# Taking the ternarize transfers out of the barrier, and waiting for them at their users

**Profiler page.** The page is one execution under the profiler, slowest core; times in us unless marked ns, Lnnn a source line. Parts: engine busy times, 40 slices in busy tenths (PEclk is TensorE's granted clock), DMA queues, the critical chain, the costliest instruction groups (busy, mean ns, idle before and its releaser), DMA issues.

```text
span 18576.2 us, 120255 instructions; the slowest of 8 cores (18280.1 to 18576.2 us)
## 1 busy us (share of the span) xinstructions
PE 10644.5 (57%) x39884; PEld 3920.3 (21%) x39884; DVE 5036.7 (27%) x7592; ACT 5011.1 (27%) x6161; POOL 112.9 (1%) x215
## 2 busy tenths in 40 slices
PE   0000558968779688797796977961333333333457
PEld 0000222423324233232242332420000010000123
DVE  0022010010000000000001000002688888888821
ACT  0000125052160441613405225021233333323300
POOL 0001000000000000000000000000000000000000
PEclk9999878888889798897898888985555555555578
DMA  9942432323324233232232332431111011110132
GB/s 116 116 106 97 108 77 84 131 72 106 108 70 140 73 105 111 69 131 86 89 131 68 111 105 77 147 96 55 43 34 35 20 34 34 35 35 22 30 108 90
DMA packets 743264, 1533.45 MB, mean 83 GB/s; under 512 B 302498, under 2 KB 425507, under 8 KB 657460
## 3 DMA queue, kind: packets, MB, share of 16 engines
q1 hardware_dynamic: 715540, 1334.90, 22.2%
q0 software_dynamic: 27120, 190.85, 6.5%
HBM read 1396.88 MB, written 292.18 MB: 91 GB/s over the span
## 4 chain that ended last, share of the span: by engine, by line
PE 38%; DVE 22%; ACT 12%; SPq 10%; DMA 9%; issue 9%; DVEq 1%; POOL 0%; ACTq 0%; POOLq 0%
PE pl L1016 10%; PE pl L1043 10%; SPq L125 8%; ACT c_at L869 8%; DVE s_ht L1495 7%; DVE s_bu L1489 4%; DVE s_cht L1510 3%; PE pl L1077 3%; PE pl L956 2%; DMA c_q<-q_scr 2%; PE pl L966 2%; SPq L123 2%; PE pl L593 1%; DMA tz_b<-wprojT 1%; DMA tz_b<-wfcm 1%
## 5 line engine op out<-in xcount | busy, mean ns | idle before, releaser
L869 ACT ACTIVATE c_at<-pl,c_cpool 128x1024 f16<-128x1024 f32 x2048 | 2078.6, 1196 | 191.9 <-PE pl L861 190.0
L1016 PE MATMUL pl<-d_hin,d_whb 128*128 128x512 bf16 x8192 | 1915.7, 401 | 87.8 <-DMA d_whb<-h1m 87.8
L1043 PE MATMUL pl<-d_hmid,d_whb 128*128 128x512 bf16 x8192 | 1897.3, 398 | 8.3 <-ACT d_hmid L1029 8.3
L1097 DVE TENSOR_TENSOR d_g<-pl,d_w3sbc 128x512 f32<-128x512 f32 x64 | 41.0, 683 | 4681.9 <-PE pl L1077 4681.9
L1553 PE MATMUL pl<-f_hh,c_onescol 128*1 128x512 bf16 x256 | 129.7, 507 | 1981.3 <-ACT f_hh L1546 1981.3
L1495 DVE TENSOR_TENSOR_SCAN s_ht<-s_at,s_st,s_bu 128x512 f32<-128x512 f32 x896 | 1150.0, 1284 | 96.0 <-DVE s_bu L1489 3.2
L1484 ACT ACTIVATE s_at<-s_dl,s_A 128x512 f32<-128x512 f32 x1024 | 705.2, 717 | 1610.2 <-DVE s_ht L1495 1574.0
L1016 PEld LDWEIGHTS pl<-d_hin,d_whb 128*128 128x128 bf16 x8192 | 835.2, 102 | 1168.3 <-issue 539.0
L1043 PEld LDWEIGHTS pl<-d_hmid,d_whb 128*128 128x128 bf16 x8192 | 830.6, 101 | 1074.6 <-issue 431.6
L855 PE MATMUL pl<-c_q,c_k 64*128 64x512 bf16 x2048 | 787.5, 390 | 470.9 <-DMA c_q<-q_scr 227.3
L1535 PE MATMUL pl<-f_xnf,f_wfb 128*128 128x512 bf16 x2048 | 878.5, 607 | 30.0 <-DMA f_wfb<-wfc16m 30.0
(11 more groups left out here) (189 smaller groups left out, 10040.4 us busy)
## 6 DMA issues: line engine op xcount, KB each, us to landing
d_whb<-h1m SPq DMA_DIRECT2D x256, 1024.0 KB, 4.8
d_whb<-h2m SPq DMA_DIRECT2D x256, 1024.0 KB, 4.9
c_v<-v_scr SPq DMA_DIRECT2D x64, 1040.0 KB, 8.2
c_k<-k_scr SPq DMA_DIRECT2D x64, 1024.0 KB, 5.3
d_w1b<-w1m SPq DMA_DIRECT2D x256, 256.0 KB, 2.8
d_w2b<-w2m SPq DMA_DIRECT2D x256, 256.0 KB, 2.9
d_w<-w3T SPq DMA_DIRECT2D x256, 256.0 KB, 4.9
f_wfb<-wfc16m SPq DMA_DIRECT2D x256, 256.0 KB, 2.6
```

What stands on the lines that cost most here:

```text
L869: e.activation(attAB[tb % NAP][:, :], self.pl[r][:, :], AF.Exp, scale=self.cp(2)),
L1016: r = e.matmul(self.pb[bank][:, :], whb[j][:, kb * 128:(kb + 1) * 128], hin[kb][:, :], start=(kb == 0), stop=(kb == HB - 1))
L1043: r = e.matmul(self.pb[bank][:, :], whb[j][:, kb * 128:(kb + 1) * 128], hmid[kb][:, :], start=(kb == 0), stop=(kb == HB - 1))
```

**Old kernel.**

| | before |
|---|---|
| time, median of 2 runs (lowest, highest) | 18686.48 us (18544.71, 18828.25) |
| time of the profiled execution | 18578.03 us |
| its span (slowest core, core 7) | 18576.2 us |
| spans of the eight cores | 18280.1 to 18576.2 us |
| busy: TensorE, VectorE, ScalarE | 57%, 27%, 27% |
| busy in 0 to 1200 us: VectorE / DMA share by 400 us | 0, 18.21, 55.84 us / 1.00, 1.00, 0.70 |
| busy in 1200 to 1600 us: TensorE / VectorE / DMA share | 0.74 us / 103.72 us / 0.29 |
| busy in 1600 to 2000 us: TensorE / VectorE / DMA share | 30.21 us / 109.33 us / 0.36 |

**Reference program.**

```python
def _absmean_core(W):
    gamma = jnp.mean(jnp.abs(W)) + EPS
    Ws = W / gamma
    Wq = jnp.sign(Ws) * jnp.minimum(jnp.round(jnp.abs(Ws)), 1.0)
    return (Wq, gamma)
...
xn = _layernorm(x, axis=-1)
s = _L0_attn_ref(xn, L0_attn_kernel, L0_attn_WO)
g = _silu(_L0_ffn_ref(xn, ...))
x = x + s * g
xn = _layernorm(x, axis=-1)
s = _L1_attn_ref(xn, ...)                      # selective scan
g = _silu(_L1_ffn_ref(xn, W_fc, ln_w, ln_b, W_proj))
#   h = gelu(xn @ absmean(W_fc).T); h = layernorm(h); h @ absmean(W_proj).T
x = x + s * g
```

**Change tried.** The barrier leaves out transfers whose name begins with `tz_` (the loads and stores of the ternarization). Waits for the last ternarize work are added at phase B's loads and value matmuls, at the start of phase D, and at the loads of the ternarized weights in F and G. The order of the instructions on each engine stays as it was.

```diff
--- before.py
+++ after.py
@@ -391,7 +391,7 @@
         p = self.p
         toks = [("e", e, p.cnt[e]) for e in ENGINES]
         dtoks = [("d", nm, s[1]) for nm, s in p.dslots.items()
-                 if not nm.startswith("cast_")]
+                 if not (nm.startswith("cast_") or nm.startswith("tz_"))]
         for e in ENGINES:
             for t in toks:
                 if t[1] != e and t[2] > 0:
@@ -528,9 +528,13 @@
             t5 = p.op("scalar", lambda e: e.activation(
                 rcol[:, :], vcol[:, :], AF.Exp, scale=self.cp(1)), waits=[t4])
             g_tz1 = self._emit_ternarize("wfcm", "wfc16m", HB, sc)
-            self._emit_ternarize("wprojT", "wproj16", HB, sc,
-                                 guard=g_tz1, bufs=self._tz_bufs,
-                                 prev=self._tz_prev)
+            g_tz2 = self._emit_ternarize("wprojT", "wproj16", HB, sc,
+                                         guard=g_tz1, bufs=self._tz_bufs,
+                                         prev=self._tz_prev)
+            self.tz_toks = [g_tz1, g_tz2]
+            self.tz_store_toks = [self.p.dtok("tz_swfcm0"),
+                                  self.p.dtok("tz_swprojT0")]
+            self.tz_sbuf_done = [self._tz_prev] + self.tz_store_toks
             st_tok = [None] * 4
             for i in range(NT):
                 j = i % 4
@@ -563,7 +567,8 @@
                 for kb in range(KB):
                     tok = p.dma("sync", f"b_w{j}", wsb[j][kb][:, :],
                                 self.d[name16][kb * 128:(kb + 1) * 128, :],
-                                waits=waits)
+                                waits=list(waits)
+                                + getattr(self, "tz_sbuf_done", []))
                 return tok
 
             st_tok = [None, None]
@@ -582,7 +587,9 @@
                             "sync", "b_xnf", xnf[kb][:, :],
                             self.d["xn0_tm"][q * QT:(q + 1) * QT,
                                              kb * 128:(kb + 1) * 128],
-                            waits=[xnf_consumed], transpose=True)
+                            waits=[xnf_consumed]
+                            + getattr(self, "tz_sbuf_done", []),
+                            transpose=True)
                     if nm in ("q", "k"):
                         for m in range(KB):
                             for hf in range(NHF):
@@ -628,7 +635,8 @@
                                                  start=(kb == 0), stop=(kb == KB - 1))
                                 return r
                             tmm = p.op("tensor", mmv,
-                                       waits=[tw, txn, vev_tok[tt % 2]])
+                                       waits=[tw, txn, vev_tok[tt % 2]]
+                                       + getattr(self, "tz_toks", []))
                             def evv(e, tt=tt, bank0=bank0, bank1=bank1):
                                 v3 = vst[tt % 2][:, :].rearrange(
                                     "p (h c) -> p h c", c=65)
@@ -819,8 +827,7 @@
             xn1_store = None
             lnapply_tok = None
             lnsq_tok = None
-            prev_guard = []
-            tz_guard = []
+            prev_guard = list(getattr(self, "tz_toks", []))
             prev_s0 = {}
             g0_guard = {}
             t_sg_prev = None
@@ -1526,7 +1533,9 @@
                     for m in (2 * n, 2 * n + 1):
                         j = m % 2
                         tl = p.dma("sync", f"f_wfl{j}", wfb[j][:, :],
-                                   self.d["wfc16m"][m], waits=[wf_tok[j]])
+                                   self.d["wfc16m"][m],
+                                   waits=[wf_tok[j]]
+                                   + getattr(self, "tz_store_toks", []))
                         bank = j
 
                         def mmf(e, j=j, bank=bank):
@@ -1662,7 +1671,8 @@
             t_wp = None
             for i in range(HB):
                 t_wp = p.dma("sync", "g_wpl", wpsb[i][:, :],
-                             self.d["wproj16"][i * 128:(i + 1) * 128, :])
+                             self.d["wproj16"][i * 128:(i + 1) * 128, :],
+                             waits=getattr(self, "tz_store_toks", []))
 
             y2_cons = None
             hn_cons = None
```

**Predicted.** The phase A barrier was taken as bound by the normalized activations' stores behind ternarization on DVE, not by ternarize stores. Terms summed to 0, at most 2 us of 18,690; predicted 18,620 us, range 18,370 to 18,830.

**After the run.** The kernel now needs 0.86% less time.

| | before | changed |
|---|---|---|
| time, median (lowest to highest, runs) | 18603.59 us (18475.16 to 19132.23, 12) | 18483.37 us (18326.09 to 18940.52, 13) |
| ratio | | 0.9914, 95% interval 0.9887 to 0.9942 |
| profiled execution, slowest core | 18576.2 us | 18703.9 us |
| instructions on that core | 120255 | 120240 |

The ratio leaves out runs in which one die is over 1% longer than the other at a lower clock, or which lie over 1.5% above the kernel's fastest, but it keeps runs in which both dies are at the lower clock. Two things disagree at once: the ratio says 0.9% faster, the profiled execution is 0.7% longer. By the plain medians of all runs the ratio is 18483.37 / 18603.59 = 0.9935.

What follows compares the result with a forecast made beforehand.

Steps and rivals of the forecast that it cites:

- The dropped waits ended last nowhere: Barrier closing phase A: last ternarize store lands by 1919.7 us, first phase B load starts at 1945.85 us; worth 0.
- At most 2.2 us to be had at the barrier: Between last store issue (1943.61 us) and first phase B load (1945.85 us); the larger part, the last store's landing, stays.
- The same waits come back at the first users: Dropped ternarize waits return at first users of those buffers and the two weights, on counts reached long before; no change.
- Nothing moves ahead: Activations are not moved ahead of ternarization; TensorE still starts at 1966.88 us and everything behind keeps its order.
- The spread decides the number: Run spread is what shows: earlier times 18,544.7 and 18,828.3 us, dies' medians 246 us apart at clocks 0.801 and 0.783.
- The way to slower: Strongest slower case: moved waits shift the eight cores, TensorE gets the lower clock on both dies; 18,830 us or little over.

Runs made afterwards that it cites:

- the last sitting: Changed kernel and unchanged program rerun on another chip, changed kernel first: 18865.88 and 18722.92 us, beside 18737.93 us for the kernel before.

**Why the prediction of no change held, and what the 0.9% was.**

**Main cause of the measured outcome.** At equal clock the change is worth nothing; the ratio of 0.9914 comes from the clock granted to the dies in those runs, and that clock, in the profiled executions, depends on how the dense phases of the two core pairs of a die overlap in time. The kernel before, unchanged and run as if it were a new one, came out at 1.0187 (1.0103 to 1.0271) and, in another sitting, at 0.9859 (0.9751 to 0.9966) of itself: more than the measured "gain" in both directions. By plain medians of all runs the first comparison is 0.9935 and the two of the unchanged program are 1.006 and 0.999; two medians of 12 and 13 runs, drawn by resampling from the 47 recorded runs of the unchanged program, have a ratio between 0.991 and 1.009 in 95% of the draws, so 0.9935 needs no cause in the kernel. The changed kernel, repeated, came out at 0.9956 (0.9901 to 1.0011) and then at 1.007 by medians. At equal clock it differs from the kernel before by +1.8 us (-10 to +14 us) of 18,600. A die with a granted clock of 0.799 or more takes 18279.5 us before and 18283.2 us after; each 0.01 of clock less adds about 165 us.

**What lowered the clock.** A die falls to 0.81 when its second pair of cores starts dense matmuls too: in a profile of the changed kernel cores 2 and 3 were first granted 0.81 at 7675.1 us, cores 0 and 1 at 1960.1 us of their own time, 5715 us apart as their last 0.81 is, and with all four cores busy the die was at 0.81 for 99.7% of the time. The pairs of a die were 0.7 to 13.4 ms apart in the 12 profiled dies that show this level; at 4.5 to 5.7 ms they spent 2.3 to 3.2 ms at 0.81 and took 18645 to 18719 us, at 12.6 to 13.4 ms 0.2 to 0.6 ms and 18286 to 18377 us. The Trainium skill, page "TensorE: Matmul & The Clock Gate", section "Seeing it yourself", describes a peak-current limiter that takes a whole die to 13/16 = 0.81 of the full clock once a third core of it starts dense matmuls. The trace agrees for four busy cores (84% to 100% of that time at 0.81) and for two (2% to 20%); with three it varied (9% to 95%). The distance is there before the barrier that the change touches, as every core's first matmul of all comes at 1219 to 1231 us of its own time, and it is milliseconds, where the changed waits move 0.1 us. That the change does not set it is argued from this and not tested by itself, and that the runs without a profile differ for the same reason is inferred from their clocks.

**The dropped waits ended last nowhere: right.** The prediction said that the last ternarize store lands about 26 us ahead of the first weight load of the next phase, because 32 tile writes and stores stand between them. On core 7 after the change it has landed by 1916.4 us, and that load starts at 1941.85 us. Making these waits three times instead of dropping them left the gap at the barrier at 1.87 us (median over cores), against 1.88 us before.

**At most 2.2 us to be had at the barrier: right as a bound, zero in fact.** The prediction put at most 2.2 us between the last issue before the barrier and the first load behind it, the larger part of it the landing of the last store. On core 7 before, the landing takes 2.1 us or more from the start of that last issue (1943.3 us, first load at 1945.85 us), so under 0.5 us was left for all waits together. The gap's median went from 1.88 to 1.98 us. The likeliest reading, argued and not tested, is that the removed waits stood ahead of the one that ends last, where SyncE sits idle anyway, while its two new ones stand behind it. 0.1 us is nothing here.

**The same waits come back at the first users: half right.** The diff adds waits in five places, but only two instructions arise, both on SyncE in front of the first weight load; the others are on counts that the barrier or program order has already covered. The loads of the ternarized weights in F and G got no wait. Fifteen instructions fewer out of 120,255 are all that is left of the change.

**Nothing moves ahead: right.** VectorE still does all ternarization before it writes the first normalized tile. The dependence that holds phase B back is that order on VectorE, which the diff does not touch; a barrier that waits for less does not help when its last wait stays.

**The spread decides the number: right in kind, too small in size.** The central time was 18,620 us and the median 18,483.37 us, inside the 18,370 to 18,830 us stated. But the range was read from two times and one profile, and single executions of the changed kernel went from 18,311 to 19,084 us over the sittings. The ratio of two medians of a dozen such runs can still be off by 0.9%. In the last sitting the changed kernel's median was 18,865.88 us, outside the stated range; that the first one fell inside is in part the luck of the draw.

**The way to slower (the moved waits shift the cores against each other and both dies fall to the lower clock): not borne out.** The clock does depend on how cores lie against each other, but by milliseconds that are there from the start, and not by waits. Both dies did fall together, as in the profiled execution after the change (0.777 and 0.784), but the unchanged program did so as well (medians over a die of 0.767 and 0.765 in one of its runs). Runs in which both dies had 0.795 or more were 7 of 16 for the changed kernel at first, then 2 of 12 and 0 of 8; for the kernel before they were 4 of 23 and 0 of 11 beside these, and 0 of 7 and 1 of 6 for its unchanged copy. In the two sittings in which both were seen side by side that is 2 of 20 against 5 of 47. With the first comparison it is 9 of 36 against 5 of 47; beside those, none of the first comparison's 12 runs before was under 18,475 us, where such runs took at most 18,408 us. A small effect on how often the clock falls can't be excluded by these counts alone; one that makes 0.9% is not needed and did not repeat.

**What to carry to other kernels.**

Before relaxing a barrier, find the wait that ends last there and ask whether it goes; taking away waits that are over 25 us earlier is worth nothing, however many they are. Where the result is under 1% on a kernel that keeps all eight cores' TensorE busy, run the unchanged program as if it were the new one, and compare dies at equal granted clock: the ratios here strayed by up to 1.9% for one program, while this comparison, over 83 runs, has an interval of 12 to 13 us to either side, or 0.07%. Then look in the traces for what lowers the clock: here it was the overlap in time of the two core pairs of a die, which no edit of the kernel had made. An interval over repeated runs that excludes 1 is no proof of an effect when runs of one program, drawn again, leave it too.

**What the runs showed of the hardware that was not expected.**

The clock granted over a whole run (median of a die's cores) varied from 0.758 to 0.802 for one and the same program, and the span of a die from 18,239 to 19,099 us, close to 165 us for each 0.01. The whole-run clocks of a die's cores agree within 0.007, while the two dies can be far apart in one run (19050 us at 0.763 and 18325 us at 0.798). Within a die the cores run in two pairs, 0 and 1, and 2 and 3 (4 and 5, and 6 and 7 on the other die), which were 0.7 to 13.4 ms apart where it could be told, and a pair ran at 1.00 in dense matmuls while the other is in a phase without them: hence 250 us at 1.00 in one profile and at 0.82 in another. Two runs of almost the same program kept level for the first 7000 us (clock 0.90 in both from 3200 us on) and parted only then, 0.81 against 0.89: the first 0.81 came at 7675 us, when the other pair of that die began its phase B, and the other run's die never had it. What sets the distance between the pairs, and so the time of a run, stays open: nothing in these runs tells it.
